# A selective scan on eight cores: sums over the states in two batches, and another order of PSUM pairs

## The chip, the cores and the metric

The kernel runs on the 8 cores of one Trainium2 chip. Each core computes one image of the batch of eight, and all run the same program. The metric is the device time of the slowest core in microseconds (us), as a median of several executions. The engines are named as the profile names them: PE is TensorE's matrix multiplication (PEld its loading of weights), DVE is VectorE, ACT is ScalarE, POOL is GpSimd, SP is SyncE, which issues the DMAs here.

## The reference

Two layers work on x (8, 64, 64, 96) in float32. Layer 0 is a group norm, a projection, a 3x3 depthwise convolution and then a selective scan in four directions; layer 1 is attention over tokens and a quantised feed-forward. Nearly all of the time is in the scan of layer 0:

```python
xs = jnp.stack([s0, s1, s0[..., ::-1], s1[..., ::-1]], axis=1)       # 4 directions, 192 channels, L = 4096
x_dbl = jnp.einsum('bkdl,kcd->bkcl', xs, x_proj_weight)
dts, Bs, Cs = jnp.split(x_dbl, [DT_RANK, DT_RANK + D_STATE], axis=2)  # rank 6, 16 states
delta = jax.nn.softplus(einsum(dts, dt_projs_weight) + bias)
def step(hst, inp):
    u_t, d_t, B_t, C_t = inp
    hst = hst * jnp.exp(d_t[..., None] * A) + (d_t * u_t)[..., None] * B_t[:, :, None, :]
    return (hst, jnp.einsum('bkdn,bkn->bkd', hst, C_t))
ys = jnp.moveaxis(yL, 0, -1) + Dk[None, :, :, None] * xs
```

So for each of 4 directions, 192 channels and 16 states a recurrence runs over 4096 positions, and the 16 states are weighed by C and summed.

## The kernel before, in words

The scan stage handles 32 chunks: 4 directions (`kk`, in the order `K_ORDER`) by 8 stretches of T = 512 positions. A chunk has 12 steps `s`. Step `s` is a pair `(pr, g)` from `STEPS`: half `pr` of the states, and group `g` of 32 channels, in the order 4, 5, 0, 1, 2, 3. The 128 partitions of a step are 4 pairs of states by 32 channels, and `a` is the state within the pair. A step passes through the engines in this order:

- **Decays** (ACT, L699): two exponentials of 128x512, written into the step's history buffer `hst[s]`. ACT makes them `AHEAD` = 3 steps ahead. Before it overwrites `hst[s]`, it waits until the sum over the previous chunk that reads this buffer is done (`summed`).
- **Drive** (PE, L965, `fill`): 32 small matmuls, each shown as two records, spread (delta x u) B into a pair of PSUM banks.
- **Scan** (DVE, L1265): two scans of 128x512, from the decays and the drive, in place in `hst[s]`.
- **Weighing** (POOL, L282, `weigh`): the history times C, again in place.
- **Sum** (PE, L975, `sum_states`): matmuls with the constant `gather` add the four pairs of states of 32 channels. Channels 0 to 127 (g = 0 to 3) go into bank 6 (`Y_BANK`), the upper 64 channels (g = 4, 5) into partitions 0 to 63 of bank 7. Each group of `sum_states(batch, a)` has one matmul per step of the batch. Matmuls whose outputs stand in different quarters of the partitions can run side by side.

PSUM has 8 banks: 6 and 7 hold the sums, the other six are three pairs. The table `TAKES` says whose pair each user gets: `3: 1` means that drive 3 is written into the pair of drive 1 and so has to wait until scan 1 is done. Two more users take a pair once per chunk, for later chunks: `turn` transposes delta x u of the next chunk `nx` (`turn_du`, L947, then saved by ACT at L662), and `project` computes the projections of the chunk after it, `then` (L928, L929). ACT turns the latter into B, C (`copy_bc`, L648) and delta (softplus, L638, with a table load before it and one after it).

The order of PE's work in a chunk is written out by hand in `PE_PLAN`. "late a" are the sums of the previous chunk's last batch, and "next s" are the first drives of the next chunk. ACT's and POOL's extra work is put at steps by `ACT_AT` and `POOL_AT` (`times_u`, L506, is delta x u; `add_sums`, L512 and L515, adds the sums to y, in directions 0, 1 and 3 of `kk`). B is turned by `turn_b` (L939: 8 matmuls into partitions 64 to 127 of bank 7), saved by `save_bt` (L655) into `bc_raw`, written to HBM by SP (`store_b`, L396) and read back spread out (`load_b`, L414). All DMAs are issued by SP, in the order of `prepare`.

## Time and profile before

| | us |
|---|---|
| median of 3 runs | 1322.22 |
| lowest and highest | 1314.62, 1326.36 |
| the profiled execution | 1322.21 |
| its span on the slowest core (core 4) | 1320.4 |
| spans of all cores | 1298.9 to 1320.4 |
| busy on core 4: PE, DVE, POOL, ACT | 1141.2, 1084.0, 992.8, 856.4 |

The page and all rows are of core 4. "Busy" is the time in which an engine has an instruction under way; a wait is the idle time before an instruction, put down to what came last. "Issue" is idle time of an engine that waited for nothing which the profile shows. The scan stage lies between about 122 and 1126 us of the span.

### The profile page before, as it was taken

The numbers are of one execution on the slowest core, as the hardware profiler recorded it, in microseconds if no ns is written. First come the engines' busy times: TensorE is split into PE (matmuls) and PEld (weight loads), VectorE is DVE, ScalarE is ACT, GpSimd is POOL, SyncE is SP. The second block draws the span as 40 slices with busy tenths as digits, with TensorE's granted clock in tenths as the row PEclk, the third lists the DMA queues.
The fourth block names the chain that finished last, engine by engine and source line by source line (L and its number), as shares of the span: only waits on it lengthen the run. The fifth ranks groups of instructions, "written<-read, shape, count | busy, mean of one in ns | idle before, by whom it ended". The sixth has DMA issues, their size and how long they took to land.

```text
span 1320.4 us, 63362 instructions; the slowest of 8 cores (1298.9 to 1320.4 us)
## 1 busy us (share of the span) xinstructions
PE 1141.2 (86%) x27916; PEld 619.7 (47%) x27916; DVE 1084.0 (82%) x1123; ACT 856.4 (65%) x1325; POOL 992.8 (75%) x580
## 2 busy tenths in 40 slices
PE   6926989999989998888999988999998887799676
PEld 3404545555555554545555544555554444122363
DVE  3782988999989998888899999899899899466366
ACT  3464767777776676667776777677766654488134
POOL 2722888999998898888998888888898798135321
PEclk7966999999999999999999999999999899699855
DMA  5004555455555555554555545555555454000001
GB/s 150 1 0 111 128 153 135 130 150 142 136 150 134 133 138 128 130 129 129 130 145 137 149 129 129 129 145 146 139 151 131 119 148 108 0 1 1 0 1 48
DMA packets 142348, 145.04 MB, mean 110 GB/s; under 512 B 67599, under 2 KB 102032, under 8 KB 142076
## 3 DMA queue, kind: packets, MB, share of 16 engines
q1 hardware_dynamic: 142076, 141.00, 42.0%
q8 instruction: 221, 3.62, 1.2%
q14 instruction: 51, 0.42, 0.1%
HBM read 122.57 MB, written 18.35 MB: 107 GB/s over the span
## 4 chain that ended last, share of the span: by engine, by line
PE 55%; DVE 17%; issue 16%; POOL 6%; ACT 3%; SPq 1%; DMA 1%; POOLq 0%; DVEq 0%; ACTq 0%
PE ps L965 24%; DVE arena L1265 13%; PE ps L975 13%; PE ps L928 5%; PE ps L929 4%; PE ps L939 2%; POOL arena L282 2%; POOL arena L540 1%; ACT arena L699 1%; PE ps L1139 1%; DVE arena L268 1%; POOL arena L574 1%; DVE u_hi L1249 1%; PE ps L888 1%; PE ps L947 1%
## 5 line engine op out<-in xcount | busy, mean ns | idle before, releaser
L1265 DVE TENSOR_TENSOR_SCAN arena<-arena,ps 128x512 f32<-128x512 f32 x768 | 909.9, 1252 | 114.4 <-PE ps L965 111.1
L282 POOL TENSOR_TENSOR arena<-arena 128x1024 f32<-128x1024 f32 x384 | 759.4, 1992 | 106.5 <-DVE arena L1265 104.4
L965 PE MATMUL ps<-arena 64*32 64x128 f32 x24576 | 486.3, 282 | 97.6 <-issue 61.7
L699 ACT ACTIVATE arena<-arena,expA 128x512 f32<-128x512 f32 x768 | 485.1, 713 | 106.7 <-PE ps L975 100.8
L965 PEld LDWEIGHTS ps<-arena 64*32 64x32 f32 x24576 | 369.8, 106 | 342.9 <-issue 338.3
L975 PE MATMUL ps<-arena,gather 128*32 128x512 f32 x1536 | 270.8, 619 | 9.4 <-POOL arena L282 7.4
L662 ACT ACTIVATE arena<-ps 128x256 f32<-128x256 f32 x64 | 31.3, 491 | 123.4 <-PE ps L947 123.2
L928 PE MATMUL ps<-u_lo,xw_lo 128*128 128x512 f32 x128 | 75.0, 669 | 25.5 <-DVEq L150 25.4
L975 PEld LDWEIGHTS ps<-arena,gather 128*32 128x32 f32 x1536 | 45.9, 109 | 95.8 <-issue 81.9
L506 POOL TENSOR_TENSOR arena<-arena,u_hi 128x512 f32<-128x512 f32 x32 | 41.0, 1280 | 40.5 <-ACT arena L638 40.5
L929 PE MATMUL ps<-u_hi,xw_hi 128*128 128x512 f32 x128 | 67.6, 610 | 0.0
L574 POOL TENSOR_TENSOR arena<-arena 128x512 f32<-128x512 f32 x16 | 32.5, 2059 | 26.9 <-ACT arena L605 26.9
L545 POOL TENSOR_TENSOR arena<-arena,power 128x4 f32<-128x4 f32 x8 | 8.1, 1011 | 50.8 <-DVE arena L1314 50.8
L638 ACT ACTIVATE arena<-ps,dtb 128x512 f32<-128x512 f32 x64 | 42.0, 686 | 5.7 <-PE ps L929 5.3
L550 POOL TENSOR_TENSOR arena<-arena,power 128x4 f32<-128x4 f32 (+1 forms) x12 | 16.6, 1382 | 37.4 <-DVE arena L1353 37.3
L638 ACT ACT_TABLE_LOAD x32 | 41.1, 1283 | 1.3 <-DMA delta_rows<-arena 0.7
L699 ACT ACT_TABLE_LOAD x32 | 41.1, 1283 | 0.6
L506 POOL TENSOR_TENSOR arena<-arena,u_lo 128x512 f32<-128x512 f32 x32 | 41.3, 1289 | 0.0
L929 PEld LDWEIGHTS ps<-u_hi,xw_hi 128*128 128x128 f32 x128 | 25.4, 198 | 32.7 <-issue 32.7
L655 ACT ACTIVATE arena<-ps 64x128 f32<-64x128 f32 x32 | 8.8, 274 | 48.2 <-PE ps L939 48.1
L928 PEld LDWEIGHTS ps<-u_lo,xw_lo 128*128 128x128 f32 x128 | 20.0, 194 | 41.6 <-issue 41.6
L904 PE MATMUL ps<-arena 96*128 96x512 f32 x90 | 38.8, 592 | 0.0
(157 smaller groups left out, 950.0 us busy)
## 6 DMA issues: line engine op xcount, KB each, us to landing
arena<-delta_rows SPq DMA_DIRECT2D x384, 128.0 KB, 3.2
arena<-b_runs SPq DMA_DIRECT2D x256, 128.0 KB
arena<-c_rows SPq DMA_DIRECT2D x256, 128.0 KB, 3.2
delta_rows<-arena SPq DMA_DIRECT2D x32, 256.0 KB, 3.0
delta_rows<-arena SPq DMA_DIRECT2D x32, 128.0 KB, 3.8
b_runs<-arena SPq DMA_DIRECT2D x256, 4.0 KB, 2.0
b_runs<-arena SPq DMA_DIRECT2D x4, 512.0 KB, 5.6
arena<-in_x SPq DMA_DIRECT2D x4, 384.0 KB, 7.0
```

What stands on the lines that cost most here:

```text
L282: return eng.tensor_tensor(ch.weighed(s)[:, :, flip], ch.span(s)[:, :, flip], c_row[:, :, flip], ALU.mult)
L506: pool.tensor_tensor(by_block(du[v]), in_time(t_l[v]), in_time(u_lo[:, ch.dir, cols] if v else u_hi[:, cols]), ALU.mult).then_inc(du_done, 1)
L574: pool.tensor_tensor(acc_lo[:, c, :], acc_lo[:, c, :], product[:, m % NSLOT, :], ALU.add).then_inc(added, 1)
L638: act.activation(t_l[v], bank(2 * ch.made_in + v), ACT.Softplus, bias=dtb[:, 1 - v, ch.k:ch.k + 1]).then_inc(delta_done, 1)
L662: act.activation(du_t[ch.par][:, :, d], bank(2 * ch.turned_in + v)[:, 0:NB * w].rearrange("p (k d) -> p k d", d=w), ACT.Copy).then_inc(dut ...
L699: act.activation(ch.span(s, a), delta_rep[:, g, :], ACT.Exp, scale=expA[:, ch.k, i:i + 1]).then_inc(decay_ready, 1)
L904: mm = pe.matmul(bank(c).rearrange("p (r w) -> p r w", w=W), wconv[:, t, :], xT_img[:, c * ROWS + dy:c * ROWS + dy + ROWS, dx:dx + W], sta ...
L928: pe.matmul(bank(2 * ch.made_in + v), xw_lo[:, ch.k, out], u_lo[:, ch.dir, cols], start=True, stop=False)
L929: pe.matmul(bank(2 * ch.made_in + v), xw_hi[:, ch.k, out], u_hi[:, cols], start=False, stop=True).then_inc(pre_filled, 1)
L965: mm = pe.matmul(to, du_t[ch.par][rows, k, g * CW:(g + 1) * CW], spots[rows, j, :, :], start=True, stop=True)
L975: mm = pe.matmul(bank(bk)[row:row + CW, :], gather[:, :], ch.weighed(s, a), start=(s == first_step(g) and a == 0), stop=(s == last_step(la ...
L1265: dve.tensor_tensor_scan(ch.span(s, a)[:, flip], ch.span(s, a)[:, flip], driven[:, :, a][:, flip], before, ALU.mult, ALU.add).then_inc(sca ...
```

## The change

`TAKES` and `PE_PLAN` are rewritten. Drive 9 takes the pair of `project`, which drive 11 took before, and drives 10 and 11 take those of 7 and 8. The sums come in two batches of six steps instead of three of four (`NPR` = 2, `NG` = 6). The upper 64 channels are summed in two halves of time: positions 0 to 255 into partitions 0 to 63 of bank 7, positions 256 to 511 into partitions 64 to 127 (`Y_HI`); copies and the last addition handle the two halves apart. B is turned beside delta x u of the next chunk, in that user's pair, with four transposes, and is saved into two buffers of its own (`b_cols`). The drive of step 3 stands in front of the late sums. ACT's copy and softplus move from step 8 to step 7, and SP writes B within the chunk before its use. The core of the diff:

```diff
 DVE_WEIGHS = []
 POOL_WEIGHS = [s for s in range(NSTEP) if s not in DVE_WEIGHS]
 
-TAKES = {"turn": 0, 3: 1, 4: 2, 5: 3, 6: "turn", "project": 4, 7: 5, 8: 6, 9: 7, 10: 8, 11: "project"}
+TAKES = {"turn": 0, 3: 1, 4: 2, 5: 3, 6: "turn", "project": 4, 7: 5, 8: 6, 9: "project", 10: 7, 11: 8}
 TAKES_BEFORE = {0: 9, 1: 10, 2: 11}
 AHEAD = 3
 
 SAVE_AT, ADD_AT = 5, 5
-ACT_AT = {"du": 2, "copy": 8, "bt": 9}
+ACT_AT = {"du": 2, "copy": 7}
 POOL_AT = {"times_u": (9, 10)}
 
-PE_PLAN = ("turn 0", "late 0", "fill 3", "turn 1", "fill 4", "late 1", "fill 5", "fill 6", "project 0", "fill 7", "project 1",
-           "fill 8", "sum 0 0", "fill 9", "turn_b", "fill 10", "sum 0 1", "fill 11", "sum 1 0", "next 0", "sum 1 1", "next 1", "next 2")
+PE_PLAN = ("turn 0", "turn 1", "fill 3", "late 0", "fill 4", "late 1", "fill 5", "fill 6", "project 0", "fill 7", "project 1",
+           "fill 8", "fill 9", "sum 0 0", "fill 10", "sum 0 1", "fill 11", "next 0", "next 1", "next 2")
...
+        def b_turn(ch):
+            return bank(Y_BANK + 1 if ch.first else 2 * ch.turned_in)[:, NB * DHI:NB * DHI + NB * NS]
...
-        COPIES = (4, 2, 2, 2)
+        COPIES = (5, 3, 3, 3)
+        Y_HI = [(slice(h * DHI, (h + 1) * DHI), slice(h * T // 2, (h + 1) * T // 2)) for h in range(2)]
...
-                    sp.dma_start(c_dram[ch.par], bc_raw[ch.d0 + NS:ch.d0 + 2 * NS, :]).then_inc(bc_stored, 16)
+                    for h in range(HALVES):
+                        sp.dma_start(c_dram[ch.par][:, h * NB * TB:(h + 1) * NB * TB].rearrange("n (k t) -> n k t", t=TB),
+                                     by_block(bc_raw[ch.d0 + NS:ch.d0 + 2 * NS, :])[:, h, :, :]).then_inc(bc_stored, 16)
 
                 def store_b(ch, pr):
                     if not ch.early:
...
                     wait_apart(sp, bt_saved, ch.n(1, 1))
                     to = f_dram[ch.par][pr]
                     for q in range(NQ):
-                        h, r0 = q * QD // TB, q * QD % TB
                         spots = bass.AP(to.tensor, to.offset + q * QD * TROW, [[TROW + RUN, QD], [QRUN, NB], [1, RUN]])
-                        sp.dma_start(spots, ch.b_t()[r0:r0 + QD, h, :, pr * RUN:(pr + 1) * RUN]).then_inc(b_written[pr], 16)
+                        sp.dma_start(spots, b_cols[ch.par][q * QD:(q + 1) * QD, :, pr * RUN:(pr + 1) * RUN]).then_inc(b_written[pr], 16)
 
...
                 def prepare(nx, then):
                     store_delta(nx)
+                    for pr in range(NPR):
+                        store_b(nx, pr)
                     load_b(nx, 0)
                     load_delta(nx, 2)
                     load_c(nx, 0)
...
                     load_delta(nx, 1)
                     if then:
                         store_c(then)
-                        for pr in range(NPR):
-                            store_b(then, pr)
                     load_b(nx, 1)
                     load_c(nx, 1)
...
-                    act.activation(bc_raw[r, :], bank(2 * ch.made_in)[r, :], ACT.Copy).then_inc(bc_copied, 1)
+                    act.activation(by_block(bc_raw[r, :]), in_time(bank(2 * ch.made_in)[r, :]), ACT.Copy).then_inc(bc_copied, 1)
 
                 def save_bt(ch):
                     act.wait_ge(b_turned, ch.n(1, 1))
                     if not ch.first:
+                        act.wait_ge(du_turned, ch.n(2, 1))
+                    if not ch.early:
                         for written in b_written:
-                            act.wait_ge(written, ch.n(16 * NQ, 0))
-                    act.activation(ch.b_t(), bank(Y_BANK + 1)[BT_ROWS, 0:2 * NB * NS].rearrange("p (h k n) -> p h k n", h=2, n=NS), ACT.Copy).then_inc(bt_saved, 1)
+                            act.wait_ge(written, ch.n(16 * NQ, -16 * NQ))
+                    act.activation(b_cols[ch.par], b_turn(ch).rearrange("p (k n) -> p k n", n=NS), ACT.Copy).then_inc(bt_saved, 1)
 
                 def save_du(ch, v):
                     act.wait_ge(du_turned, ch.n(2, v + 1))
...
                     if not ch.first:
-                        act.wait_ge(summed, ch.n(3, s // 4 - 2))
+                        act.wait_ge(summed, ch.n(NPR, pr + 1 - NPR))
...
                 def turn_b(ch):
                     wait_apart(pe, bc_copied, ch.n(1, 1))
-                    if not ch.first:
-                        wait_apart(pe, bt_saved, ch.n(1, 0))
                     r = slice(ch.d0, ch.d0 + NS)
-                    for h in range(2):
-                        for k in range(NB):
-                            at = (h * NB + k) * NS
-                            mm = pe.matmul(bank(Y_BANK + 1)[BT_ROWS, at:at + NS], bc_raw[r, steps(h, k)], ident[r, r], start=True, stop=True)
+                    for k in range(NB):
+                        mm = pe.transpose(b_turn(ch)[:, k * NS:(k + 1) * NS], bc_raw[r, k * P:(k + 1) * P], ident[r, r])
                     mm.then_inc(b_turned, 1)
 
...
-                    wait_weighed(lambda eng, *w: eng.wait_ge(*w), pe, ch, 4 * batch + 3)
-                    for s in range(4 * batch, 4 * batch + 4):
+                    wait_weighed(lambda eng, *w: eng.wait_ge(*w), pe, ch, NG * batch + NG - 1)
+                    def gather_rows(out, moving, s, g):
+                        return pe.matmul(out, gather[:, :], moving, start=(s == first_step(g) and a == 0), stop=(s == last_step(lambda p, q: q == g) and a == 1))
+                    for s in range(NG * batch, NG * batch + NG):
                         g = STEPS[s][1]
-                        bk, row = (Y_BANK, CW * g) if g < 4 else (Y_BANK + 1, CW * (g - 4))
-                        mm = pe.matmul(bank(bk)[row:row + CW, :], gather[:, :], ch.weighed(s, a),
-                                       start=(s == first_step(g) and a == 0), stop=(s == last_step(lambda p, q: q == g) and a == 1))
+                        if g < NG - 2:
+                            mm = gather_rows(bank(Y_BANK)[CW * g:CW * (g + 1), :], ch.weighed(s, a), s, g)
+                        else:
+                            for rows, cols in Y_HI:
+                                row = rows.start + CW * (g - (NG - 2))
+                                mm = gather_rows(bank(Y_BANK + 1)[row:row + CW, cols], ch.weighed(s, a)[:, cols], s, g)
```

Three places in the order of instructions, for a chunk in the middle of the stage. On PE, L965 (L960 after the change) is a drive, L975 (L968) the sums, L928/L929 (L927/L928) the projections, L939 (L934) the turn of B, L947 (L942) that of delta x u. First PE from the second projection on (drive 8, sums, drive 9, turn of B), before:

```order
L928 MATMUL ps<-u_lo,xw_lo 128x512
L929 MATMUL ps<-u_hi,xw_hi 128x512
L965 MATMUL ps<-arena 32x128 [waits scan_done]
L965 MATMUL ps<-arena 32x128 x31
L975 MATMUL ps<-arena,gather 32x512 [waits weighted,y_copied]
L975 MATMUL ps<-arena,gather 32x512 x3
L965 MATMUL ps<-arena 32x128 [waits scan_done]
L965 MATMUL ps<-arena 32x128 x31
L939 MATMUL ps<-ident,arena 64x16 [waits bc_copied,bt_saved]
L939 MATMUL ps<-ident,arena 64x16 x7
```

and with the change:

```order
L927 MATMUL ps<-u_lo,xw_lo 128x512
L928 MATMUL ps<-u_hi,xw_hi 128x512
L960 MATMUL ps<-arena 32x128 [waits scan_done]
L960 MATMUL ps<-arena 32x128 x31
L960 MATMUL ps<-arena 32x128 [waits delta_done,bc_copied]
L960 MATMUL ps<-arena 32x128 x31
L968 MATMUL ps<-arena,gather 32x256 [waits weighted,y_copied]
L968 MATMUL ps<-arena,gather 32x256 x3
L968 MATMUL ps<-arena,gather 32x512 x4
```

Drive 9 now follows drive 8 at once and waits for the softplus (`delta_done`) rather than for a scan; a group of sums has four matmuls of 256 columns and four of 512, and the turn of B has left this place. The start of the chunk on PE, before (transposes, late sums, drive 3, transposes, drive 4):

```order
L947 MATMUL ps<-ident,arena 128x64 [waits scan_done,du_done]
L947 MATMUL ps<-ident,arena 128x64 x3
L975 MATMUL ps<-arena,gather 32x512 [waits weighted]
L975 MATMUL ps<-arena,gather 32x512 x3
L965 MATMUL ps<-arena 32x128 [waits scan_done]
L965 MATMUL ps<-arena 32x128 x31
L947 MATMUL ps<-ident,arena 128x128 [waits du_done]
L947 MATMUL ps<-ident,arena 128x128 x3
```

and with the change:

```order
L934 MATMUL ps<-ident,arena 128x16 [waits scan_done,bc_copied]
L934 MATMUL ps<-ident,arena 128x16 x3
L942 MATMUL ps<-ident,arena 128x64 [waits du_done]
L942 MATMUL ps<-ident,arena 128x64 x3
L942 MATMUL ps<-ident,arena 128x128 [waits du_done]
L942 MATMUL ps<-ident,arena 128x128 x3
L960 MATMUL ps<-arena 32x128 [waits scan_done]
L960 MATMUL ps<-arena 32x128 x31
L968 MATMUL ps<-arena,gather 32x256 [waits weighted]
```

All turns now stand together, and the late sums behind drive 3. Third, ACT in the first direction, with the change, from the decays of step 7 on (L698 decays, L673/L674 and L683/L685 `copy_sums`, L644 `copy_bc`, L636 softplus):

```order
L698 ACTIVATE arena<-arena,expA 128x512 [waits delta_loaded2,summed]
L698 ACTIVATE arena<-arena,expA 128x512
L673 ACTIVATE y_d<-u_lo,dsum 128x512
L674 ACTIVATE y_hi<-u_hi,dsum 64x512
L683 ACTIVATE arena<-ps 128x512 [waits y_added,summed]
L685 ACTIVATE arena<-ps 64x256 x2
L698 ACTIVATE arena<-arena,expA 128x512 [waits delta_loaded0,summed]
L698 ACTIVATE arena<-arena,expA 128x512
L698 ACTIVATE arena<-arena,expA 128x512 [waits delta_loaded0,summed]
L698 ACTIVATE arena<-arena,expA 128x512
L644 ACTIVATE arena<-ps 32x2x4x64 [waits b_turned,bc_stored,pre_filled]
L636 ACT_TABLE_LOAD [waits delta_stored,du_done]
```

Before, the decays of step 10 stood ahead of `copy_bc` too, and the wait for the late sums (`summed`) fell on the decays of step 8; now it falls on those of step 6.

## Rows read from the trace of the kernel before

**Rows 1.** The profile's page: its header.
```profile
span 1320.4 us, 63362 instructions; the slowest of 8 cores (1298.9 to 1320.4 us)
```

**Rows 2.** One stretch, the scan stage: length, busy us of PE, PEld, DVE, ACT, POOL (instructions), clock.
```profile
125.00:1122.00 997.00, 901.92 (x26960) 508.69 (x26952) 906.82 (x766) 693.03 (x1088) 887.44 (x491) 0.98 0.54 136
```

**Rows 3.** Page, part 4: the chain that ended last, by engine.
```profile
PE 55%; DVE 17%; issue 16%; POOL 6%; ACT 3%; SPq 1%; DMA 1%; POOLq 0%; DVEq 0%; ACTq 0%
```

**Rows 4.** Who waited for whom, 125 to 1122 us: total us, times, longest.
```profile
POOL arena L282 <- DVE arena L1265: 104.0, 183, 2.2
DVE arena L1265 <- PE ps L965: 86.9, 123, 2.2
PE ps L965 <- issue: 61.7, 70, 2.2
```

**Rows 5.** All scans (L1265): ns min/median/max, first and last start.
```profile
L1265 DVE TENSOR_TENSOR_SCAN arena<-arena,ps x768: 1192/1255/1283, 123.6 to 1122.4; 128x512 f32<-128x512 f32 x192
```

**Rows 6.** Timeline of PE from 600 us: start, us, instructions, idle before.
```profile
602.62 1.07 PE L975 MATMUL ps<-arena,gather 128*32 128x512 f32 x8
603.62 1.20 PE L965 MATMUL ps<-arena 64*32 64x128 f32 x64
604.75 0.66 PE L947 MATMUL ps<-ident,arena 128*128 128x128 f32 x4
...
612.28 1.13 PE L928 MATMUL ps<-u_lo,xw_lo 128*128 128x512 f32 x2
...
614.20 1.20 PE L965 MATMUL ps<-arena 64*32 64x128 f32 x64
...
618.38 1.91 PE L975 MATMUL ps<-arena,gather 128*32 128x512 f32 x8
620.22 1.19 PE L965 MATMUL ps<-arena 64*32 64x128 f32 x64
621.34 1.10 PE L939 MATMUL ps<-ident,arena 16*64 16x16 f32 x16
622.37 1.19 PE L965 MATMUL ps<-arena 64*32 64x128 f32 x64
```

**Rows 7.** Timeline of DVE, the same chunk.
```profile
618.52 2.45 DVE L1265 TENSOR_TENSOR_SCAN arena<-arena,ps 128x512 f32<-128x512 f32 x2 [0.56 <-PE ps L965]
```

**Rows 8.** Timeline of POOL from 223 us.
```profile
225.78 2.00 POOL L282 TENSOR_TENSOR arena<-arena 128x1024 f32<-128x1024 f32 x1 [0.34 <-DVE arena L1265]
228.12 2.00 POOL L282 TENSOR_TENSOR arena<-arena 128x1024 f32<-128x1024 f32 x1 [0.34 <-DVE arena L1265]
...
237.11 1.28 POOL L512 TENSOR_TENSOR y_d<-arena,y_d 128x512 f32<-128x512 f32 x1
...
239.89 7.91 POOL L282 TENSOR_TENSOR arena<-arena 128x1024 f32<-128x1024 f32 x4
247.74 1.29 POOL L506 TENSOR_TENSOR arena<-arena,u_hi 128x512 f32<-128x512 f32 x1
```

**Rows 9.** Timeline of ACT: two chunks' pieces.
```profile
232.44 0.71 ACT L677 ACTIVATE y_hi<-u_hi,dsum 64x512 f32<-64x512 f32 x1
233.06 0.58 ACT L685 ACTIVATE arena<-ps 128x512 f32<-128x512 f32 x1
...
602.73 0.38 ACT L662 ACTIVATE arena<-ps 128x256 f32<-128x256 f32 x1 [2.29 <-PE ps L947]
...
610.57 3.78 ACT L699 ACTIVATE arena<-arena,expA 128x512 f32<-128x512 f32 x6
614.30 0.59 ACT L648 ACTIVATE arena<-ps 32x512 f32<-32x512 f32 x1
...
616.20 0.69 ACT L638 ACTIVATE arena<-ps,dtb 128x512 f32<-128x512 f32 x1
```

**Rows 10.** PE with the clock at its lower level, at the stage's start.
```profile
127.73 1.96 PE L965 MATMUL ps<-arena 64*32 64x128 f32 x64
```

**Rows 11.** Busy time and clock (columns as in rows 2) of one whole chunk.
```profile
224.00:254.00 30.00, 27.83 (x852) 16.07 (x852) 29.12 (x26) 23.18 (x37) 28.10 (x16) 1.00 0.54 142
```

## What the change does to the time, predicted

> **What bounds the kernel now.** I read the page's header first. The slowest core spans 1320.4 us, and the execution took 1322.2 us, which is also the median of the runs shown, so what a term takes off the span it takes off the median [rows 1]. Then the busy time by stretch. In 997 us of the scan stage DVE is busy 907 us, PE 902 and POOL 887, and ACT only 693 [rows 2]. Three engines at 90% say that the waits decide, not one total. The chain of what ended last runs 55% over PE and 17% over DVE [rows 3]. The waits say the same: DVE's scans wait 86.9 us in 123 pieces for PE's drives. POOL's 104 us are waits for scans and follow from those [rows 4].
>
> From the first scan at 123.6 us to the end of the last, 1122.4 + 1.3, there are 1000 us for 32 chunks, **31.25 us a chunk** [rows 5]. When nothing holds DVE up, POOL's weighings start 2.34 us apart, at 225.78 and 228.12 us, each released by a scan [rows 8]. So one step is D = 2.345 us, and twelve are 28.1. The missing 3.1 us a chunk are DVE's waits, and the timeline shows where they come from. From 612.28 us (first projection) on, PE goes without idle time through projections, drives, sums and the turn of B [rows 6]. DVE's step at 618.52 starts 0.14 us after PE has gone over from drive 8 to the next item, at 618.38, having waited 0.56 us for it [rows 6, 7]; there are 123 such waits, about four a chunk [rows 4]. Drives 7 to 10 have only two pairs in turn, since the projections hold the third up to drive 11. So PE has to make each within one step, with 1.8 us of sums or 1.9 us of projection in between.
>
> **The change, part by part.** Lengths on PE are distances between starts.
>
> *Sums.* A group of the old batch 0 has drives' groups 4, 5, 0, 1, of which 4 and 0, and 5 and 1, share a quarter of the partitions. It lasts from 618.38 to 620.22, 1.84 us; a group with four different quarters lasts from 602.62 to 603.62, 1.00 us [rows 6]. So one more pass of 512 columns costs 0.84 us. Old work in a chunk: 2 x 1.84 + 4 x 1.00 = 7.68 us. A new group is one pass of 512 columns over four quarters and one of 256 columns over four quarters, 1.00 + 0.42 = 1.42 us; four of them 5.68 us. **That saves 2.0 us a chunk.** No row has a group with halves. The ends are 1.00 (halves free, saves 3.7) and 1.84 (a half costs a full pass, saves 0.3). I take 1.42, since time went with the number of passes.
>
> *Turn of B.* From 621.34 to 622.37, 1.03 us, leaves the tight part. Four transposes come instead at the chunk's start. The nearest row is of four transposes of 128x128, 0.66 us [rows 6], and the new ones have 16 columns instead of 128. I take 0.35, which saves 0.7 (ends 0.4, at that row's price, and 1.0, at none). Together PE has **2.7 us less a chunk**.
>
> *Pairs.* I lay the new order out with D, the drive at 1.13 us (603.62 to 604.75) and the projection at 1.92 (612.28 to 614.20) [rows 6], from the start of the chunk's scan 0, with 0.1 us for a release. Scan s then ends at (s+1)D. All the turns, at 0.35 + 0.4 + 0.66, 2.4 to 3.8; drive 3 4.7 to 5.9 (needed at 7.0); late sums to 7.3; drive 4 to 8.4 (9.4); late sums to 9.9; drive 5 to 11.0 (11.7); drive 6 to 12.1 (14.1); projection to 14.1; drive 7 to 15.2 (16.4); projection to 17.1; drive 8 to 18.3 (18.8); drive 9 to 19.4 (21.1); sums to 20.9; drive 10 to 22.0 (23.5); sums to 23.4; drive 11 to 24.5 (25.8); next 0 to 25.6 (28.1). Every drive comes in time, with 0.5 to 2.5 us to spare. After that POOL or DVE is the bound.
>
> *POOL* does nothing new. Weighings in a row take 7.85 us for four, 1.96 each; adding the sums takes from 237.11 to 239.89, 2.78; the two products with u 1.29 each [rows 8]. That is 12 x 1.96 + 2.78 + 2.58 = **28.9 us** in directions 0, 1 and 3 of the order, and 26.1 in direction 2, where nothing is added. So the floor is 28.9 us for 24 chunks (POOL) and 28.1 for 8 (DVE): 918 us for the stage. At most 1000 - 918 = **82 us** can go.
>
> *ACT.* Its history buffers now come free later: the decays of step 6 wait for the late sums, where those of step 8 did. By the layout these end at 9.9. Behind them stand decays 6 and 7 (0.63 each, 2.5), the copies of the sums (0.58, and for the halves twice the 0.38 of the nearest copy of 256 columns, 1.3), decays 8 and 9 (2.5), the copy of B and C with the table load behind it 1.90 (614.30 to 616.20), two softplus 0.69 each [rows 9]. That is 9.6 us, so delta is done at 19.5, and drive 9 waits for it: 19.6 to 20.7, in time for 21.1. In the first direction two scalings of y come in, 0.62 each (232.44 to 233.06) [rows 9]: drive 9 ends at 21.9, 0.8 late, in 8 chunks. **It gives back 6 us.** The copies of halves could cost from 0.29 (half of a whole one) to 0.58 each, which moves drive 9 by 0.4 us at most. Elsewhere ACT idles 30% and hides what is added.
>
> *SP.* B is written in this chunk rather than the one before. Its eight DMAs leave the queue behind the delta loads and stand between store_delta and the first load of B, which waits for drive 5 anyway, at 11.0; B is saved at about 4.1. C's store is one DMA more, in a queue that waits for drives. I cost both at nothing. If SP were late, drives 0 or 6 would wait.
>
> *Fetch stalls.* PE stands 61.7 us on "issue", 70 times, 0.88 us each, within drives [rows 4]. The number of PE instructions a chunk hardly changes, so they stay. The spare times above take up most of one; I let a third through, **21 us** (ends 0 and 62).
>
> *Ends.* The last late sums have two steps more each, and DVE adds in three pieces instead of two; one turn of B leaves the prologue. I take +2 us.
>
> Sum: 82 - 6 - 21 - 2 = 53 us. **1322 - 53 = 1269 us**, with 1241 if nothing comes back, and 1310 if all stalls come through. At the dear end of the groups with halves, 1.84 us, PE saves 0.3 + 0.7 us a chunk and stays the bound: 32 us, 1290.
>
> **A rule that speaks against it.** In the stage, weight loads keep PE busy 509 of 997 us, 51% [rows 2]. The Trainium skill (Perfetto Trace Analysis, Identifying the Most-Contended Engine) holds that matmul busy time says little of TensorE's headroom, and wants the share of weight loads looked at. By it PE has half its time free, less PE work brings nothing, and the sum would be about 0. The waits for drives speak against it here; it is the first rival.
>
> **The rivals.**
> 1. *PE is not the bound, the waits are latency between engines; no change.* For: PEld at 51% [rows 2]. Against: DVE starts right behind drives that PE made without a pause [rows 6, 7]. The time would be 1315 to 1325. 8%.
> 2. *ACT takes PE's place.* Drive 9 has only 0.4 us to spare behind the softplus. If POOL (at its floor, so behind) or a stall puts the late sums 1.5 us back, every chunk's scan 9 is 1 us late: 32 us back, **1300**. For: three engines in a ring. Against: ACT idles 30%. 15%.
> 3. *All margins hold, stalls are swallowed:* **1243**. 10%.
> 4. *Slower, by the clock.* The granted clock is 0.98 in the stage [rows 2]. At the lower level, 1.2 GHz, a drive takes 1.96 us (127.73 us) instead of 1.13 [rows 10, 6]. PE's work becomes 28.1 less 24.3 (12 drives 13.6, projections 3.8, sums 5.7, turns 1.3), so it idles 4 us a chunk in small pieces. If the clock is low for 8 us in each chunk, PE does 4.6 us of work in them and 3.4 are lost. The spare times take 0.9 of these and DVE gets 2.5. From 1.7 us a chunk on all of the gain is gone, and at 2.5 it is 1322 - 53 + 80 = **1349**. Against: in a chunk in which DVE ran six steps at its full pace, and PE waited for it, the clock stayed at 1.00 [rows 8, 11]. 7%. The Trainium skill (TensorE: Matmul & The Clock Gate, A second HAM failure mode) describes such micro-idling between matmul groups as a cause of the clock going up and down; by it this rival would be the likely one.
>
> **How the numbers follow.** The forecast has 60%, the rivals 8, 15, 10 and 7. The forecast's own range is 1241 to 1310. For 8 in 10 I take 1240 to 1312, which takes in rivals 2 and 3 and leaves out most of 1 and 4. About 1%, 13 us, is what a measurement of this kernel can tell. Faster by more: 60 + 15 + 10, less 2 for the weak end of rival 2, 83%. Within: 8 + 2, 10%. Slower: 7%.
>
> **What the changed profile would show.** DVE's waits for L960 down from 87 to about 30 us; the sums' groups 1.4 us apart; POOL's waits for DVE down from 104 to under 50, POOL and DVE first by busy share; a wait of PE for ACT's softplus in front of drive 9, in the first direction; drives at 1.13 us and the clock at 0.98. It is wrong if PE still runs without idle time there, if the sums take 1.8 us a group, if ACT's decays end DVE's waits, or if the clock falls.

## The result, and the profile after

The changed kernel took **1340.2 us** (median of 4 runs, 1333.66 to 1343.03), the kernel before 1320.2 (4 runs, 1314.62 to 1326.36): a ratio of 1.0143, 95% interval 1.0082 to 1.0204. A second measurement (e16, below) gave 1.0155 (1.0115 to 1.0195). The forecast was 1269, with a range up to 1312: wrong in size and in sign.

The changed kernel's page, its header and its part 4:

```profile
span 1340.9 us, 63681 instructions; the slowest of 8 cores (1319.9 to 1340.9 us)
...
PE 46%; issue 20%; ACT 17%; DVE 10%; POOL 5%; SPq 1%; DMA 1%; POOLq 0%; DVEq 0%; ACTq 0%
```

Its scan stage (columns as in rows 2):

```profile
125.00:1122.00 997.00, 835.19 (x26777) 506.42 (x26778) 900.23 (x758) 690.42 (x1112) 874.34 (x484) 0.95 0.52 135
```

DVE, which should have become the bound, did 758 scans in this window instead of 766 [rows 2]. The window ends before the changed kernel's stage does, whose last scan ends at 1135.9 us (1123.7 before). The whole stages, from the first scan to the end of the last, before and after:

```profile
123.60:1123.70 1000.10, 903.53 (x27016) 509.82 (x26999) 909.92 (x769) 694.41 (x1089) 888.77 (x491) 0.98 0.54 136
123.00:1135.90 1012.90, 845.84 (x27140) 512.85 (x27123) 913.94 (x769) 694.65 (x1118) 887.95 (x491) 0.95 0.52 135
```

So PE's work fell by 58 us, from 904 to 846, and the stage still grew by 13. The clock fell from 0.98 to 0.95. In the chain [rows 3] PE and DVE gave way to ACT, 3% to 17%, and to "issue", 16% to 20%. Who waited for whom in the stage, against rows 4:

```profile
ACT arena L698 <- PE ps L968: 232.9, 61, 7.3
POOL arena L283 <- DVE arena L1263: 116.4, 183, 2.2
PE ps L960 <- issue: 90.8, 78, 3.3
DVE arena L1263 <- PE ps L960: 90.3, 112, 2.6
PE ps L960 <- ACT arena L636: 39.6, 28, 2.6
```

L960 is the drive (L965 before) and L968 the sums. DVE waits as long for drives as before (86.9). PE's stalls grew by half, from 61.7. The last line is new: 28 of the 32 chunks have PE waiting for the softplus (L636). One chunk on PE:

```profile
606.16 0.39 PE L934 MATMUL ps<-ident,arena 16*128 16x16 f32 x4 [0.22 <-issue]
606.48 1.05 PE L942 MATMUL ps<-ident,arena 64*128 64x64 f32 x8
608.34 1.18 PE L960 MATMUL ps<-arena 64*32 64x128 f32 x64 [0.82 <-DVE arena L1263]
609.45 1.50 PE L968 MATMUL ps<-arena,gather 128*32 128x256 f32 x16
610.88 1.19 PE L960 MATMUL ps<-arena 64*32 64x128 f32 x64
...
620.74 1.20 PE L960 MATMUL ps<-arena 64*32 64x128 f32 x64
623.23 1.18 PE L960 MATMUL ps<-arena 64*32 64x128 f32 x64 [1.29 <-ACT arena L636]
...
629.08 2.29 PE L960 MATMUL ps<-arena 64*32 64x128 f32 x117
632.26 2.20 PE L960 MATMUL ps<-arena 64*32 64x128 f32 x127 [0.88 <-issue]
636.88 0.45 PE L960 MATMUL ps<-arena 64*32 64x128 f32 x12 [2.43 <-issue]
...
638.98 1.96 PE L960 MATMUL ps<-arena 64*32 64x128 f32 x64
640.87 1.80 PE L968 MATMUL ps<-arena,gather 128*32 128x256 f32 x16
```

The sizes of the new work are as forecast: turn of B 0.32 us (606.16 to 606.48), a group of sums 1.43 (609.45 to 610.88), a drive 1.11 (608.34 to 609.45). Drive 9 waits for the softplus at 623.23. Then the row of drives 11, next 0, 1, 2 starts at 629.08 and is cut twice by "issue", 0.88 and 2.43 us. Behind it the next chunk's drive 3 takes 1.89 us (638.98 to 640.87) instead of 1.11. The clock in three pieces of this stretch:

```profile
630.00:634.00 4.00, 3.12 (x190) 2.62 (x178) 3.65 (x4) 4.00 (x7) 4.00 (x4) 1.00 0.33 79
634.00:638.00 4.00, 1.57 (x45) 0.98 (x30) 3.92 (x4) 1.43 (x3) 4.00 (x3) 1.00 0.37 99
638.00:642.00 4.00, 4.00 (x82) 2.67 (x84) 2.69 (x3) 2.31 (x5) 4.00 (x3) 0.57 0.71 208
```

PE is busy 1.57 of 4 us, and in the next 4 us, in which it is busy throughout, the granted clock is 0.57: most of this piece runs at 1.2 GHz, the lower of the two levels. ACT's chain behind the late sums:

```profile
613.57 2.57 ACT L698 ACTIVATE arena<-arena,expA 128x512 f32<-128x512 f32 x4 [4.19 <-PE ps L968]
616.04 0.57 ACT L683 ACTIVATE arena<-ps 128x512 f32<-128x512 f32 x1
616.52 0.77 ACT L685 ACTIVATE arena<-ps 64x256 f32<-64x256 f32 x2
617.19 2.55 ACT L698 ACTIVATE arena<-arena,expA 128x512 f32<-128x512 f32 x4
...
621.66 1.26 ACT L636 ACTIVATE arena<-ps,dtb 128x512 f32<-128x512 f32 x2
```

From 613.57 to 622.92, where the second softplus ends, it takes 9.35 us; the forecast had 9.6.

**Where in the chunk.** I worked the means below out of the traces: all cores, chunks 2 to 30 of the stage (counted from 0) without each direction's first, us from the start of the chunk's scan 0. First row: the forecast's layout. e15 is the changed kernel with the old table of pairs.

```
                 end of drive                                scan starts
             3     4     5     8     9    10    11     3     4     8    10    11    12
forecast   5.9   8.4  11.0  18.3  20.7  22.0  24.5   7.0   9.4  18.8  23.5  25.8  28.1
before     6.3   9.1  11.9  19.8  22.8  25.2  28.3   7.1   9.7  19.9  25.4  28.4  30.8
after      6.9  10.1  12.8  20.4  22.9  26.0  28.9   7.4  10.3  20.5  26.1  28.9  31.3
e15        6.8  10.0  12.7  20.3  21.6  24.7  27.8   7.3  10.2  20.4  25.2  27.9  30.3
```

After is late from drive 3 on and never catches up. It is behind e15 from drive 9 on only, by 1.3 us there and 1.0 at the chunk's end. DVE's idle time before each step, the time at the low clock and the number of times that the clock fell, summed over the stage, mean of the cores:

```
             DVE idle before step                          low clock    falls
             0-2   3+4    5-7    8    9    10    11   all   steps 1-3   all
before       3.6  11.0   12.3  11.0 18.7   4.9  16.4   78       7      29 us    6
after        3.4  28.6    8.2  12.2 10.2  14.9  12.0   90      75      97      21
e15          2.9  23.7    9.6  12.2  0.2   4.1  11.6   64      61      76      16
e9           3.6  30.6    6.2  10.0  6.2   1.8   7.2   65      60      77      18
```

### The profile page after: what moved, and what is told of

Same layout as the page of the kernel before. It is cut to its first block, busy times and chain, and to the rows that moved or that the text cites. A ratio compares the mean times of both kernels' runs of the same rounds, so it can differ in the third digit from the quotient of the medians.

```text
span 1340.9 us, 63681 instructions; the slowest of 8 cores (1319.9 to 1340.9 us)
## 1 busy us (share of the span) xinstructions
PE 1089.3 (81%) x28044; PEld 624.5 (47%) x28044; DVE 1088.9 (81%) x1124; ACT 858.9 (64%) x1356; POOL 992.3 (74%) x580
## 4 chain that ended last, share of the span: by engine, by line
PE 46%; issue 20%; ACT 17%; DVE 10%; POOL 5%; SPq 1%; DMA 1%; POOLq 0%; DVEq 0%; ACTq 0%
PE ps L960 21%; PE ps L968 15%; ACT arena L698 8%; DVE arena L1263 6%; PE ps L942 2%; POOL arena L538 1%; ACT arena L636 1%; ACT L636 1%; ACT arena L644 1%; PE ps L1137 1%; DVE arena L269 1%; POOL arena L572 1%; PE ps L927 1%; DVE u_hi L1247 1%; PE ps L886 1%
## 5 line engine op out<-in xcount | busy, mean ns | idle before, releaser
L698 ACT ACTIVATE arena<-arena,expA 128x512 f32<-128x512 f32 x768 | 488.1, 712 | 246.8 <-PE ps L968 232.9
L960 PE MATMUL ps<-arena 64*32 64x128 f32 x24576 | 495.8, 287 | 161.1 <-issue 90.8
L960 PEld LDWEIGHTS ps<-arena 64*32 64x32 f32 x24576 | 379.8, 108 | 381.5 <-issue 379.9
L968 PE MATMUL ps<-arena,gather 128*32 128x256 f32 (+1 forms) x2048 | 216.4, 534 | 10.6 <-issue 5.8
L927 PE MATMUL ps<-u_lo,xw_lo 128*128 128x512 f32 x128 | 73.5, 657 | 26.5 <-DVEq L150 25.4
L968 PEld LDWEIGHTS ps<-arena,gather 128*32 128x32 f32 x2048 | 58.0, 116 | 73.3 <-issue 47.6
L928 PE MATMUL ps<-u_hi,xw_hi 128*128 128x512 f32 x128 | 66.6, 602 | 0.0
L653 ACT ACTIVATE arena<-ps 128x64 f32<-128x64 f32 x32 | 7.1, 222 | 58.3 <-PE ps L934 58.3
L636 ACT ACTIVATE arena<-ps,dtb 128x512 f32<-128x512 f32 x64 | 40.7, 684 | 1.1 <-PE ps L928 0.7
L1060 PE MATMUL ps<-arena,u_lo 128*64 128x512 f32 (+3 forms) x64 | 36.9, 687 | 5.0 <-POOL arena L538 5.0
L942 PE MATMUL ps<-ident,arena 64*128 64x64 f32 (+1 forms) x256 | 39.4, 291 | 0.9 <-issue 0.9
L928 PEld LDWEIGHTS ps<-u_hi,xw_hi 128*128 128x128 f32 x128 | 24.9, 194 | 31.7 <-issue 31.6
L927 PEld LDWEIGHTS ps<-u_lo,xw_lo 128*128 128x128 f32 x128 | 19.8, 192 | 42.1 <-issue 42.1
```

The source lines that it names most:

```text
L636: act.activation(t_l[v], bank(2 * ch.made_in + v), ACT.Softplus, bias=dtb[:, 1 - v, ch.k:ch.k + 1]).then_inc(delta_done, 1)
L698: act.activation(ch.span(s, a), delta_rep[:, g, :], ACT.Exp, scale=expA[:, ch.k, i:i + 1]).then_inc(decay_ready, 1)
L927: pe.matmul(bank(2 * ch.made_in + v), xw_lo[:, ch.k, out], u_lo[:, ch.dir, cols], start=True, stop=False)
L928: pe.matmul(bank(2 * ch.made_in + v), xw_hi[:, ch.k, out], u_hi[:, cols], start=False, stop=True).then_inc(pre_filled, 1)
L942: mm = pe.transpose(bank(2 * ch.turned_in + v)[:, k * w:(k + 1) * w], du[v][r, k * P:(k + 1) * P], ident[r, r])
L960: mm = pe.matmul(to, du_t[ch.par][rows, k, g * CW:(g + 1) * CW], spots[rows, j, :, :], start=True, stop=True)
```

## The experiments

Ratios are to the kernel before in the same session, with 95% intervals. The kernels named "as before" in the table of pairs have `9: 7, 10: 8, 11: "project"` and the copy of B and C at step 8.

**e1, e2, e3: one item of PE's order moved.** e1 has `"fill 10", "fill 11", "sum 0 1"`, e2 `"fill 8", "sum 0 0", "fill 9"`, e3 `"turn 1", "late 0", "fill 3", "late 1", "fill 4"`.

> The changed kernel with one item moved: 'sum 0 1' stands behind drive 11 instead of in front of it, so that no more than three drives stand in a row (before: four, drive 11 and the next chunk's first three). Theory F (drives in a row use up PE's instructions faster than they arrive; the stalls are followed by a low clock): the stalls before drives fall from 90.8 us by a third or more, the clock in the stage rises from 0.95 towards 0.97, and the time falls by 10 to 20 us, to about 1325. Theory A (drive 9 behind ACT's softplus is the bound): that wait stays at 28 times 1.4 us and the time stays at 1340. Theory C (the clock falls because PE has less to do, wherever its pauses lie): clock and time as in the changed kernel.

> The changed kernel with 'sum 0 0' in front of drive 9 instead of behind it: PE sums while ACT works on the softplus. Theory A: PE's wait for the softplus falls from 39.6 us to under 10, and the time by 15 to 30 us, to 1310 to 1325. Theory F: that wait goes too, but the four drives in a row stay, and with them stalls of about 90 us and the low clock; the time falls by less than 10 us.

> The changed kernel with the late sums in front of drives 3 and 4 instead of 4 and 5: the history buffers of steps 6 to 11 come free one drive (1.1 us) earlier, so ACT's chain to the softplus starts earlier. Theory A: PE's wait for the softplus shrinks by about 1 us each, to about 10 us in all, and the time by 10 to 20 us, unless POOL's last weighing comes late and PE waits for it at the chunk's start. Theory F: stalls and clock as in the changed kernel, and a time within 8 us of it.

1.0066 (1.0029 to 1.0102), 1.0111 (1.0027 to 1.0196), 1.0069 (1.0022 to 1.0116). e3 takes PE's wait for the softplus from 39.6 to 2.4 us, since the late sums and with them ACT come earlier, and wins half of the loss back, no more: DVE's idle time goes to step 3 (39.0 us). e2 takes the same wait to 6.3 us and wins 0.3%, which is within the noise. So the loss does not go with that wait alone. e1 leaves the wait as it is (41.0 us), takes the stalls only from 90.8 to 78.0, and wins as much as e3.

**e4 and e15: the table of pairs and the copy step as before, the rest changed.**

```diff
-TAKES = {..., 9: "project", 10: 7, 11: 8}
+TAKES = {..., 9: 7, 10: 8, 11: "project"}
-ACT_AT = {"du": 2, "copy": 7}
+ACT_AT = {"du": 2, "copy": 8}
```

> The changed kernel with the old table of pairs (drive 9 in the pair of drive 7, 10 in that of 8, 11 in the projection's) and ACT's copy at step 8 as before; sums in halves, turns and the order of PE are as changed. Theory A: PE's wait for the softplus in front of drive 9 is gone (drive 11 waits for it, with time to spare), and the time falls to about 1310. Theory F: the four drives in a row stay, stalls of about 90 us and clock 0.95 too, and the time stays above 1330.

> e4 once more with more rounds, beside the changed kernel on the same chip: 0.992 as before, 2% below the changed kernel, if the new pairs with their wait for the softplus are what turned the change into a loss. If it comes out at 1.00, as e9 and e7 did, then undoing the pairs brings the change to no more than no difference.

> The changed kernel itself once more, as the measure for the other three on this chip: 1.014.

0.9922 (0.9883 to 0.9960); repeated with five rounds 0.9952 (0.9916 to 0.9988), beside the changed kernel again at 1.0155. The stage of e15 and its waits:

```profile
125.00:1122.00 997.00, 846.23 (x27113) 510.95 (x27114) 916.35 (x787) 703.15 (x1127) 887.33 (x492) 0.96 0.52 136
```

```profile
PE ps L960 <- issue: 106.6, 110, 2.4
...
DVE arena L1263 <- PE ps L960: 64.9, 95, 2.4
...
PE ps L960 <- DVE arena L1263: 27.8, 45, 1.6
```

There is no wait for the softplus, though the stalls are longer (106.6 us) than in the changed kernel. The last scan ends at 1102.8 us instead of 1135.9, so the window takes in work behind the stage, and its 787 DVE instructions are not scans alone. The whole stage:

```profile
122.70:1102.80 980.10, 833.57 (x27140) 507.70 (x27123) 910.18 (x769) 695.68 (x1118) 887.56 (x491) 0.97 0.53 139
```

**The new table, with the copy step, costs 2.0%, 27 us** (e16 against e15, which were measured together). With it in the changed order, drive 9 waits 1.4 us on average for the softplus in 28 chunks; the table above shows the 1.0 us a chunk that stays.

**e7, e8, e9, e12, e13, e14: the table in other surroundings.** e7 is e15 with the order of e1. e8 is the kernel before with the new table (copy at 7, B at 8). e9 has the new batches and B's turn with du alone, PE's order else as before: `"turn 0", "late 0", "fill 3", "turn 1", ..., "fill 8", "sum 0 0", "fill 9", "fill 10", "sum 0 1", "fill 11", ...`, table and copy step as before. e12 is e9 with the new table and copy at 7, e13 with copy at 7 alone, e14 with the new table alone.

> The changed kernel with the old table of pairs and ACT's copy at step 8 (as in e4) and 'sum 0 1' behind drive 11 (as in e1). If the two costs add up: e4's 0.992 less another 0.5 to 0.8%, so 0.985, about 1297 to 1303 us. If one hides the other, the ratio stays at 0.992.

> The kernel before with one part of the change alone: drive 9 in the projection's pair, 10 and 11 in those of 7 and 8, ACT's copy at step 7 and the save of B at step 8. Here the sums stand between drives 8 and 9 and the decays of steps 6 and 7 do not wait for the late sums, so ACT's chain is shorter. Theory A (the new pairs cost because ACT's chain behind the late sums is late): no PE wait for the softplus above 10 us, and a time within 0.5% of before or a little faster. Rival (the new table costs by itself, whatever the chain): 1% slower or more.

> The changed kernel with the pairs, ACT's copy (step 8) and PE's order as before as nearly as they can be: turn 0 (with the turn of B), late 0, drive 3, turn 1; 'sum 0 0' in front of drive 9, 'sum 0 1' in front of drive 11. What is left of the change is the sums in two batches and halves and the turn of B. Theory F+C (long rows of drives give fetch stalls, and pauses of about 2 us within a few us at the chunk's border make the clock fall): turns and sums between the drives spread the pauses, clock 0.97, and PE has 2.7 us less work a chunk: 0.985, about 1295 us. Rival (the sums in two batches cost by themselves, since they leave PE four light stretches instead of six): stalls stay near 100 us and the time at 0.99 to 1.00.

> e9 with the new table of pairs and ACT's copy at step 7. In e9's order PE sums while ACT makes the softplus. Theory A (the new pairs cost through ACT's chain behind the late sums): PE waits for the softplus under 15 us, and the time is within 0.3% of e9. Rival from e8 (the new pairs cost by themselves): 1% slower than e9.

> e9 (old pairs, sums between the drives) with ACT's copy and softplus at step 7 instead of 8. Between e9 (0.9995) and e12 (1.0125) stand the new table of pairs and this move. Theory P (the table costs, since PE runs ahead through drives 9 to 11 and then stands at the scans): this kernel stays within 0.3% of e9. Rival M (the move of ACT's work costs, since the decays of step 10 and the delta loads behind them come 3 us later): it is 1% slower than e9.

> e9 with the new table of pairs and ACT's copy left at step 8, so that the softplus is 1.3 us later and drive 9 has to wait for it. Theory P: as e12 (1.0125) or slower, by the wait for the softplus of about 1 us a chunk, 1.01 to 1.03. Rival M: as e9 but for that wait.

e7 0.9970 (0.9942 to 0.9998; not the 0.985 of two gains that add up), e8 1.0111 (1.0066 to 1.0155), e9 0.9995 (0.9961 to 1.0030), e12 1.0125 (1.0069 to 1.0182), e13 0.9985 (0.9950 to 1.0019), e14 1.0233 (1.0196 to 1.0270). Two things follow.

First, **the cheaper sums and the cheap turn of B bring nothing measurable by themselves** (e9), with PE's busy time in the whole stage down from 904 to 844 us:

```profile
120.90:1097.90 977.00, 844.17 (x27140) 507.50 (x27123) 908.89 (x769) 695.37 (x1118) 886.85 (x491) 0.95 0.52 140
```

Second, the table costs over 1% in the old order too, where PE hardly waits for the softplus: 6.2 us in e12, and none on the slowest core of e8. The copy step is not it (e13). With the copy left at step 8 the table costs another 1.1% (e14), with 30.4 us of waits for the softplus. The traces show the place within the chunk: before steps 9 to 11 DVE idles 33 us in e12, and 15 in e9 and 14 in e13 (mean of the cores). PE's stalls on "issue" inside drive 10 are 17.1 us in e12, and 7.5 and 7.8 in the other two. The direction is not as clear. Against e13 nearly all of the loss lies in the first one, in which ACT has the scalings of y as well: 243.6 us became 255.3, and the other three together went from 734.3 to 736.9. But against e9, which was measured together with e12, the first went from 247.4 to 255.3 and the others from 725.8 to 736.9. The traced execution of e12 was also 1.1% slower than its median. Why the table costs this part, these runs don't show.

**e5, e6: less data beside the instructions.** From each direction's second chunk on, the broadcast loads of delta and of C (not shown, the same edit) carry 64 columns. e5 is the changed kernel, e6 the kernel before.

```diff
+cols = slice(0, T if ch.first else 64)
-sp.dma_start(delta_rep[j * CW:(j + 1) * CW, 2 * i:2 * i + 2, :], pair).then_inc(delta_loaded[i], 16)
+sp.dma_start(delta_rep[j * CW:(j + 1) * CW, 2 * i:2 * i + 2, cols], pair[:, :, cols]).then_inc(delta_loaded[i], 16)
```

> The changed kernel with nearly no data loads in the stage: from the second chunk on the loads of delta and C bring 64 columns instead of 512 and 1024, so the scan works on old values of both in the rest; all instructions, waits and the number of DMAs stay. Theory F with the addition that the instructions come over the same 16 DMA engines as the data: the stalls before drives fall from 90.8 us to under 30, the clock in the stage goes to 0.98 or more, and the time falls by 30 us or more. Theory C (clock falls because PE has less to do, spread over many pauses): the clock stays at 0.95 or lower. Theory A (the softplus in front of drive 9) keeps its 40 us of waits, and the time stays above 1310.

> The kernel before with the same cut in its loads of delta and C. Theory F: its stalls of 61.7 us fall to under 25 as well, the time falls, but by less than in the changed kernel (10 to 25 us), since its rows of drives are shorter; the kernel with light loads and the change is then faster than the kernel before with light loads, as forecast. If the stalls stay in both, the instructions' arrival does not depend on the data traffic.

0.9978 (0.9950 to 1.0006) and 0.9873 (0.9832 to 0.9913). The stage and then PE's waits, of e5 and then of e6:

```profile
125.00:1122.00 997.00, 849.23 (x27113) 511.87 (x27112) 918.42 (x786) 702.46 (x1127) 887.27 (x492) 0.94 0.26 63
```

```profile
PE ps L961 <- ACT arena L637: 44.4, 28, 2.6
PE ps L961 <- issue: 44.3, 52, 2.8
```

```profile
125.00:1122.00 997.00, 909.29 (x27005) 507.94 (x27006) 918.02 (x792) 707.47 (x1108) 891.84 (x495) 0.98 0.27 63
```

```profile
PE ps L966 <- issue: 40.7, 52, 2.0
```

With half the DMA share (0.52 to 0.26, and 0.54 to 0.27) the stalls fall from 90.8 to 44.3 and from 61.7 to 40.7, so they depend on the data traffic; that instructions and data compete for the same path would explain it, but no trace shows an instruction's arrival. It is worth 1.3% to the kernel before and 1.7% to the changed one, which with light loads is still 1.1% behind. So it is little of what parts them. And **the clock stayed at 0.94 in e5**: with the stalls halved there were 22 falls a core, against 21 in the changed kernel.

**e10, e11: what makes the clock fall.** e10 is the changed kernel with `"turn 0", "fill 3", "turn 1", "late 0"`; e11 is e9 with each group of sums cut in two halves that stand behind different drives, so that up to drive 11 no two drives stand in a row; next 0 to 2 still do.

> The changed kernel with one item moved: the second turn of delta x u stands behind drive 3 and no longer with the other turns in front of it. Theory C (the pause in front of drive 3 and the run of transposes at the chunk's border make the clock fall): fewer falls than the changed kernel's 22, clock 0.96 to 0.97, time 5 to 10 us less. Theory F or A: no change beyond 0.4%.

> e9 with each group of sums cut in two halves of three steps, and a half put behind nearly every drive, so that up to drive 11 no two drives stand in a row except 5 and 6's neighbours. Theory F: the stalls before drives fall under 60 us, and the time by another 0.5 to 1% against e9. Rival (the total of light stretches counts, not how they are cut): stalls and time as in e9 within 0.3%.

1.0306 (1.0254 to 1.0357) and 1.0014 (0.9974 to 1.0054). The stage and PE's waits of e10, then of e11 (its whole stage):

```profile
125.00:1122.00 997.00, 838.04 (x26544) 510.20 (x26533) 892.80 (x750) 684.53 (x1101) 866.84 (x479) 0.93 0.51 134
```

```profile
PE ps L960 <- issue: 74.6, 64, 2.8
PE ps L960 <- ACT arena L636: 44.9, 28, 2.6
PE ps L960 <- DVE arena L1263: 31.6, 32, 1.5
```

```profile
121.10:1111.20 990.10, 923.79 (x27140) 506.99 (x27123) 913.52 (x769) 691.91 (x1118) 886.65 (x491) 0.97 0.52 138
```

```profile
PE ps L960 <- issue: 50.6, 43, 3.0
```

e10 has fewer stalls than the changed kernel (74.6 against 90.8) but waits longer for DVE, in front of drive 3 above all (24.8 us of its waits for scans, against 11.7). Its clock is 0.93 against 0.95, with 29 falls a core. Its drive 4, behind the moved turn, also ends 0.7 us later in the chunk, at 10.8 us, and DVE idles 42 us before step 4 instead of 19. e11 keeps the clock at 0.97 with 7 falls, and pays for it with 80 us more work on PE than e9 (924 against 844): half a group takes 1.48 or 1.06 us, where a whole one takes 1.50. The ratios of e9 and e11 can't be told apart.

**e17, e18: the row of four drives broken.** e17 is e15 with `"fill 10", "fill 11", "next 0", "sum 0 1", "next 1", "next 2"`; e18 also has the first group behind drive 10.

> The kernel of e15 (changed kernel, table of pairs and copy step as before) with the second group of the sums of batch 0 moved from between drives 10 and 11 to behind next 0. The row of four drives (11, next 0, 1, 2) becomes 10, 11, next 0 and then, behind the group, next 1, 2. Nothing else. In e15 PE's gaps inside next 0 to 2 make 65 of 98 us per core, most falls of the clock begin in steps 1 and 2, and DVE idles 24 us per core before steps 3 and 4. Theory (the place of the stalls: a row of drives with no group of sums in it outruns the supply of instructions, the clock falls behind it, and drives 3 and 4 come late): gaps in next 1 and 2 fall to a half, falls in steps 1 and 2 get fewer, DVE idles at most 15 us before steps 3 and 4, ratio 0.980 to 0.988. Rival (the stalls only move, as many instructions have to come in the same time): gaps turn up in drives 10, 11 and next 0, steps 3 and 4 stay at 20 us or more, ratio 0.992 to 1.000.

> As e17_row_broken, and the first group of the sums of batch 0 moved as well, from in front of drive 10 to in front of drive 11: drives 8, 9, 10, group, 11, next 0, group, next 1, 2. The group may wait for POOL less and drive 10 comes 1.4 us earlier. Theory (rows of drives are what stalls; ends of rows matter where DVE is close): DVE's idle time before step 10 goes to under 2 us, gaps in drive 10 grow by 5 to 10 us, ratio within 0.5% of e17. Rival (PE's lead decides alone, stalls go along with anything): better than e17 by over 0.5%, since drive 10 and with it 11 come earlier.

1.0150 (1.0117 to 1.0183) and 1.0148 (1.0108 to 1.0188), worse than either expectation. PE's gaps inside next 0 to 2 fell from 65 to 39 us a core (e17), as the theory said, while those in drive 11 grew from 6 to 16. But DVE's idle time before steps 3 and 4 fell from 24 to 20 us only, and a new wait of 39 us stands before step 0. It is in e17's waits:

```profile
DVE arena L1263 <- PE ps L960: 49.3, 69, 2.2
DVE arena L1263 <- ACT arena L698: 46.1, 30, 3.6
PE ps L960 <- DVE arena L1263: 41.6, 50, 3.4
```

The decays L698 write history buffers that the sums of batch 0 read. With the group later, ACT is late for the next chunk's first scan. And PE, sooner through its row, now waits for scan 1 (before drive 3, 26 us a core against 12.5): the clock falls in steps 1 and 2 rose from 12 to 18 a core. My theory that the stalls of the row alone make the front late has fallen: fewer of them went with more falls of the clock.

## Why the prediction was wrong

*Sizes of the changed work: right.* 1.43 us for a group (1.42 forecast), 0.32 for the turn of B (0.35), ACT's chain 9.35 (9.6). PE's busy time fell by 58 us of the 86 that 2.7 us a chunk make. The other 28 fit what the low clock costs, 29 us as worked out below.

*"Every drive comes in time, with 0.5 to 2.5 us to spare": this step failed first.* The layout laid PE's items end to end at the durations of an undisturbed chunk, and stopped at next 0. Next 1 and next 2, which wait for scans 10 and 11, were not laid out. In the mean of the changed kernel's chunks next 2 ends 3.1 us after scan 0 starts, so the turns start at 3.3 instead of 2.4 and end at 4.9, and drive 3 starts at 5.3 instead of 4.7. It then takes 1.6 us, not 1.13, and the late sums behind it 1.8, not 1.42, so that drive 4 ends at 10.1 us where 9.4 was needed. Drives 3 to 5 stand where 65 of the 97 us at the low clock lie (steps 2 and 3), behind the row with most of the stalls and PE's wait for scan 1. With 2 us lost there, nothing is left over for drive 8 (20.4 against 18.8).

*The ACT term was mis-sized: 6 us forecast, and 27 for the table and copy step that it belongs to* (e16 against e15, 2.0%). Its chain was right, its start wrong. The late sums end at 11.5 us, not 9.9, because of the step before, so the softplus is late in 28 chunks of 32 rather than in the 8 of the first direction. But not all of the 27 us is that wait: in e12 the table costs 1.3% over e9 with a wait of 6.2 us. For this part of the table's price the forecast had no term.

*The term "Fetch stalls" was mis-sized too.* "They stay" was wrong: 61.7 became 90.8 us. The number of instructions stayed, but not their place. Of the 61.7, 39 stood inside drives 4 to 6; 57 of the 90.8 stand inside next 1 and next 2, the third and fourth drive of the new row, at 1.8 us each. What they cost may be more than their own time, as the clock falls most often in steps 1 and 2, right behind them.

*Ends:* from the last scan on, the mean core takes 203.3 us instead of 198.6; in all kernels with the new batches 199.5 to 204, with the old ones 197 to 201. I had +2; in this pair of traces it is +4.7.

*The rivals.* Rival 2 (ACT takes PE's place) described one part of the mechanism closely: late sums 1.6 us back, drive 9 and the chunk's end 1 us late, priced at 32 us. I gave it 15% and took it as an alternative to the forecast, when it follows from any lateness in drives 3 to 5. Rival 4 (the clock) named another part, and slower as the outcome, but assumed too long a time at the low clock: it is 3 us a chunk (97 us in 32 chunks), not 8. At 1.96 instead of 1.13 us a drive, the 68 us more at the low clock are 29 us of PE's work; that is an estimate, and not all of it reaches the chunk's length. My argument against it was one chunk with the clock at 1.00, in which PE's pauses were short [rows 11]; the changed kernel makes them longer and puts them side by side. By the Trainium skill (TensorE: Matmul & The Clock Gate, A second HAM failure mode) pauses between groups of matmuls make the clock go up and down. The traces agree: 6 falls a core before, 21 after, 29 in e10. Rival 1 got its number in e9 (0.9995), but not by its mechanism: on average DVE still starts 0.1 to 0.2 us behind drives 3, 8, 9 and 11. PE is the bound there, and stands elsewhere.

*What stays open.* How much of the 47 us that are missing in e15 (1310 us where the forecast without its ACT term gives 1263) is the clock and how much the stalls: no run changes the clock alone. The 1.3% that the new table costs with hardly a wait for the softplus. And drive 3 in front of the late sums by itself: e15 and e9 differ in that and in the place of a group of sums, by 0.4%, and their intervals overlap.

Of the kernels that load all their data the best is e15, the new sums and B's turn with the old table: 0.9922 and 0.9952 in two measurements.

## What to carry to other kernels

An engine that is the bound in some places and stands in others gives back little when its work is cut: lay its items out with mean durations from several chunks, stalls and low clock in them, all the way round the loop, and see whether the tightest place keeps its margin. A buffer that is handed on earlier ties its new user to whoever frees it; price the case in which that one is as late as the rest of the chunk. Take a rival that is set off by the lateness of another step as part of the forecast, not beside it.

## What the runs showed of the hardware

- In the chunk shown, a row of small matmuls (64 x 32 weights, 128 columns, each with its own weight load) runs 117 and 127 matmuls and then stands 0.9 and 2.4 us on "issue". Halving the DMA share of data from 0.52 to 0.26 took half of that away in the changed kernel, a third in the kernel before.
- The granted clock fell behind pauses that were short each (on "issue" at most 3.3 us in the changed kernel), and not behind those on "issue" alone. With the stalls halved (e5, 44.3 us) there were 22 falls a core against 21; with fewer stalls and longer waits for DVE there were 29 (e10).
- A PE with less to do had the lower clock: busy 904 and 924 us in the whole stage and clock 0.98 and 0.97 (before, e11), but 846 and 844 us and 0.95 in both (after, e9). Less work alone does not fix it: e15 is busy 834 us at 0.97, and e10 has the changed kernel's instructions at 0.93.
